# Gelu experts: the low part of every fourth hidden tile moves from GpSimd to VectorE

## The chip, the cores and the metric

One core of a Trainium2 chip (trn2) runs the whole program: four sequences of 1024 tokens, one after the other, in one launch. The metric is the device time of that launch in microseconds, the median of several runs. It was 2116.76 us before the change (three runs, 2116.47 to 2118.14).

## The reference, cut to what matters

The reference is a tower of five layers over `x` of 4 x 1 x 1024 x 64: a token mixer, attention with relative positions, causal attention with SwiGLU experts, a cosine attention that keeps the 64 nearest keys, and Gelu experts. The change lies in the last:

```python
def _L1_ffn_ref(x, Wg, bg, W1, b1, W2, b2):
    ...
    gate_logits = xf @ Wg + bg
    top_w, top_i = jax.lax.top_k(gate_logits, TOP_K)
    top_w = jax.nn.softmax(top_w, axis=-1)
    w_dense = jnp.sum(jax.nn.one_hot(top_i, E, dtype=xf.dtype) * top_w[..., None], axis=1)
    out = jnp.zeros_like(xf)
    for e in range(E):
        h = jax.nn.gelu(xf @ W1[e] + b1[e], approximate=False)
        out = out + w_dense[:, e:e + 1] * (h @ W2[e] + b2[e])
```

There are E = 8 experts of 256 hidden features, and `xf` of one sequence is 1024 x 64.

## The kernel before

The kernel keeps the activations on chip and goes through the layers A (token mixer), B, C (attentions), M (SwiGLU experts), D (cosine attention) and E (Gelu experts) for each sequence; a barrier of all engines ends a sequence. Each engine has its program written out by hand, in its own block, and the engines meet at counting semaphores (`wait_ge`, `then_inc`).

Products are made in a reduced format, fp32r. To keep float32 accuracy, the kernel splits a number into a high part, rounded to that format, and a low part, the rest, and multiplies both.

The Gelu experts work on the transposed activations: 16 blocks of 128 hidden features (`NG` = 16) times 2 halves of 512 tokens give 32 tiles of 128 x 512, tile n holding block n % 16 of half n // 16. Tile n passes through five steps:

- up, TensorE (`up_e`, L1025 and L1026): two matmuls into half a PSUM bank pair `S`, four tiles ahead of the rest;
- Gelu, ScalarE (L1533): from `S` into `activated`, three slots;
- gate product, VectorE (L2111): `activated` times the gate of the tile's expert, which TensorE has spread over all partitions in a PSUM bank `R` (`spread`, L1202, one for two tiles), into `hidden`, three slots;
- high part, ScalarE (`hidden_hi`, L1452, which calls `copy`, L1343): `hidden` rounded into `probsT[:, 0]`, `SPLIT` = 3 slots;
- low part, GpSimd (`hidden_lo`, L950): `hidden` minus the high part into `probsT[:, 1]`, three slots;

and then down, TensorE (`down`, L1209 and L1213): two matmuls, high part and low part, added up over the 16 blocks of a half in a PSUM bank `C[j]`. With the first block of a half goes a float32 matmul of the gates with the biases (L1212).

The order on each engine is fixed. TensorE's round n holds, for even n, a spread, then down of tile n - 3, then up of tile n + 4. ScalarE's round n holds Gelu n and then the high part of tile n - 1. GpSimd makes the low parts one by one:

```python
for n in range(rounds):
    pool.wait_ge(sem(f"{name}_hi"), n + 1)
    if n:
        pool.wait_ge(sem(f"{name}_lo"), n)
    if n >= SPLIT:
        pool.wait_ge(sem(f"{name}_down"), n - SPLIT + 1)
```

so each waits for its high part, for the low part before it and for the slot to be read. VectorE's gate product n waits for Gelu n, for its spread gate and, by `hidden_free` (L1682), for low part n - 3, which frees its slot of `hidden`. Down n waits for low part n, the high part of tile n + 3 for down n, and Gelu n for gate product n - 3.

In the first three sequences (`more`) the next sequence's token mix is finished within this stage: TensorE has eight small matmuls in rounds 25 to 28 (`mix_out`, L478), and VectorE some steps behind gate products 29 to 31 (L484, L488, L492) and then the first normalisation of the next sequence (L496, L1575, L1576, a power on GpSimd at L505, L510). Behind gate product 20 VectorE adds up the first half's result (`experts_half`, L1688), and at the end the second half's, and the sum over experts goes into `h` (L1693).

The SwiGLU experts (M) use the same functions `hidden_lo`, `hidden_free` and `down` with 24 tiles.

In the profile, tiles have the names of the buffers that they lie in: `hidden` and `activated` are `probs`, `S` is `scores`, `R` is `ring`, `C` is `context`, the weights are `region`.

Of the kernel before, what the change touches and what calls it, by code (L numbers as in the profile page):

```python
# [35 lines left out]
E = 8  # L36
# [9 lines left out]
SPLIT = 3  # L46
# [92 lines left out]
def build(nc, t, out):  # L139
    with ExitStack() as ctx:  # L140
# [5 lines left out]
        def sem(name):  # L146
            if name not in sems:
                sems[name] = spare_sems.pop() if spare_sems else ctx.enter_context(nc.semaphore(name))
            return sems[name]
# [86 lines left out]
        probsT = sb("probsT", [P, 2, SPLIT, HALF], F32R)  # L236
# [49 lines left out]
        def f(ap):  # L286

            return ap.bitcast(F32)
# [63 lines left out]
        threshold, inverse = ([cut[:, k + i, :] for i in range(2)] for k in (14, 16))  # L352
        chosen, beyond = cut[:, 18, :], cut[:, 19, :]
        all_rows = cut[:, 20, 0:1]

        def apart_until(m):

# [489 lines left out]
        for seq in range(B):  # L847
            AD.woven = more = seq < B - 1
            by_vector_rows = BY_VECTOR[more]
            with nc.Block() as block:  # L850
# [89 lines left out]
                @block.gpsimd  # L940
                def _(pool):
                    def hidden_lo(name, rounds):

                        for n in range(rounds):
                            pool.wait_ge(sem(f"{name}_hi"), n + 1)
                            if n:
                                pool.wait_ge(sem(f"{name}_lo"), n)
                            if n >= SPLIT:
                                pool.wait_ge(sem(f"{name}_down"), n - SPLIT + 1)
                            nc.gpsimd.tensor_tensor(probsT[:, 1, n % SPLIT, :], hidden[:, n % 3, :],  # L950
                                                    f(probsT[:, 0, n % SPLIT, :]), ALU.subtract)\
                                .then_inc(sem(f"{name}_lo"), 1)

                    for n in range(len(POWERS) if more else GELU_POWER + 1):
                        if n == 0:

                            nc.gpsimd.memset(f(ones_stack[D:D + 2, :]), 1.0).then_inc(sem("padded"), 1)
                            pool.wait_ge(sem("padded"), 1)
                            nc.gpsimd.memset(f(q1[:, :, T:T + 1]), 0.0).then_inc(sem("padded"), 1)
                            pool.wait_ge(sem("padded"), 2)  # L960
                            pool.wait_ge(sem("kept"), 80)
                            nc.gpsimd.memset(f(q1_more[:, :, T:T + 1]), 0.0).then_inc(sem("padded"), 1)
                            pool.wait_ge(sem("padded"), 3)
                            nc.gpsimd.memset(f(k_content[0:D]), 0.0).then_inc(sem("padded"), 1)
                            pool.wait_ge(sem("padded"), 4)

                            turned = sem("B_prep_turn")
                            for hh in range(1, H):
                                pool.wait_ge(sem("B_prep_dve"), 4 * hh + 2)
                                pool.wait_ge(turned, 2 * hh)  # L970
                                nc.gpsimd.tensor_tensor(b_late_turn[hh], b_q1_turn[hh], b_late_turn[hh], ALU.add)\
                                    .then_inc(turned, 1)
                                pool.wait_ge(turned, 2 * hh + 1)
                                pool.wait_ge(sem("B_prep_act"), 2 * hh + 2)
                                nc.gpsimd.tensor_tensor(b_q1[hh][D:P, 0:T], b_late_turn[hh][D:P, :], f(b_q1[hh][D:P, 0:T]),
                                                        ALU.subtract).then_inc(turned, 1)

                            pool.wait_ge(turned, 2 * H)
                            pool.wait_ge(sem("B_prep"), PREP * H)
                            pool.wait_ge(sem("padded"), 4)  # L980
                            nc.gpsimd.memset(fm2[D:D + 1, :], 1.0).then_inc(sem("padded"), 1)

                            pool.wait_ge(AB.s("scores"), 4 * AB.groups)
                            pool.wait_ge(sem("padded"), 5)
                            nc.gpsimd.memset(f(c_keys[0][D:P, :]), 0.0).then_inc(sem("padded"), 1)  # L985
                            pool.wait_ge(sem("padded"), 6)
                            nc.gpsimd.memset(f(c_keys[1][0:D, :]), 0.0).then_inc(sem("padded"), 1)
                            pool.wait_ge(sem("padded"), 7)
                        pool.wait_ge(sem("power_base"), n + 1)
                        raise_to(n).then_inc(sem("powered"), 1)  # L990
                        if n == SEARCH_POWER:
                            for i, m in enumerate(BY_POOL):
                                pool.wait_ge(sem("D_apart"), apart_until(m))
                                if i:
                                    pool.wait_ge(sem("D_below"), i)
                                nc.gpsimd.tensor_tensor(apart[m], apart[m], apart_far[i], ALU.subtract).then_inc(sem("D_below"), 1)

                        for name, power, rounds in (("M", SWIGLU_POWER, 2 * NQ), ("E", GELU_POWER, 2 * NG)):
                            if n == power:
                                if name == "E":  # L1000
                                    pool.wait_ge(sem("D_products"), AD.n_products())
                                pool.wait_ge(sem("powered"), n + 1)
                                nc.gpsimd.memset(f(gate_stack), 0.0).then_inc(sem(f"{name}_cleared"), 1)
                                pool.wait_ge(sem(f"{name}_cleared"), 1)
                                hidden_lo(name, rounds)
# [3 lines left out]
                def _(pe):  # L1009
# [195 lines left out]
                    def down(name, m, per_half, weights):  # L1205

                        j, q = m // per_half, m % per_half
                        pe.wait_ge(sem(f"{name}_lo"), m + 1)
                        mm(C[j][:], weights[:, q, :], probsT[:, 0, m % SPLIT, :], start=(q == 0), stop=False,  # L1209
                           skip_group_check=True)  # L1210
                        if name == "E" and q == 0:
                            mm(C[j][0:D, :], b2e[:], fm2[0:E, half(j)], start=False, stop=False, skip_group_check=True)  # L1212
                        mm(C[j][:], weights[:, q, :], probsT[:, 1, m % SPLIT, :], start=False,  # L1213
                           stop=(q == per_half - 1), skip_group_check=True).then_inc(sem(f"{name}_down"), 1)
# [333 lines left out]
                def _(dve):  # L1548
# [127 lines left out]
                    def gates_lo(name):  # L1676
                        for j in range(2):
                            dve.wait_ge(sem(f"{name}_gates_hi"), j + 1)
                            v.tensor_tensor(gate_stack[D // 2:D // 2 + E, half(j)], C[j][0:E, :],
                                            f(gate_stack[0:E, half(j)]), ALU.subtract).then_inc(sem(f"{name}_gates_lo"), 1)  # L1680

                    def hidden_free(name, n):  # L1682
                        if n >= 3:
                            dve.wait_ge(sem(f"{name}_lo"), n - 2)

                    def experts_half(name, j):
                        dve.wait_ge(sem(f"{name}_sum_copied"), j + 1)
# [416 lines left out]
                    step(v.reciprocal(gs[:, 0], gs[:, 0]))  # L2104
                    v.tensor_tensor(gates[:], gates[:], e_bcast(gs[:, 0]), ALU.mult).then_inc(sem("E_gates"), 1)
                    gates_lo("E")
                    for n in range(2 * NG):
                        dve.wait_ge(sem("E_activated"), n + 1)
                        dve.wait_ge(sem("E_spread_gate"), n // 2 + 1)
                        hidden_free("E", n)  # L2110
                        v.tensor_tensor(hidden[:, n % 3, :], activated[:, n % 3, :], R[n // 2 % 2][:], ALU.mult)\  # L2111
                            .then_inc(sem("E_hidden"), 1)
                        if n == NG + SPLIT + 1:
                            experts_half("E", 0)
                        elif more and n == 2 * NG - 3:
                            dve.wait_ge(sem("A_out"), 1)
                            before_step(rectified_low())
                        elif more and n == 2 * NG - 2:
                            dve.wait_ge(own, n_own[0])
                            before_step(rectified())  # L2120
                        elif more and n == 2 * NG - 1:
                            dve.wait_ge(own, n_own[0])
                            step(sum_over_features(shift, f_tok[:]))
# [126 lines left out]
```

## Time and profile before

| | us |
|---|---|
| median of three runs | 2116.76 |
| lowest, highest | 2116.47, 2118.14 |
| the profiled execution, its own time | 2118.36 |
| its span in the trace | 2116.6 |
| TensorE matmuls, busy | 1615.6 (76%) |
| VectorE, busy | 1563.5 (74%) |
| ScalarE, busy | 1176.3 (56%) |
| GpSimd, busy | 494.1 (23%) |

The mean granted clock of TensorE was 0.838 of full speed. Busy shares are means over the whole span, which holds four passes through six unlike stages; the Gelu experts take some 52 us of each pass, from the first gate product (546.93 us in the first sequence) to the addition into `h`. Engines: PE is TensorE, PEld its weight loads, DVE VectorE, ACT ScalarE, POOL GpSimd.

### The profile page before, as it was taken

What the parts mean: (1) busy time and instruction counts of PE and PEld (TensorE: products, weight loads), DVE (VectorE), ACT (ScalarE), POOL (GpSimd) and SP (SyncE); (2) the same over time, 40 slices, a digit from 0 to 9 for tenths busy, and PEclk for the clock granted to TensorE, in tenths of its full rate; (3) what the DMA queues carried; (4) which work ended last, traced back from release to release, by engine and by line L of the source; (5) the groups of instructions that cost most, each with busy time, mean ns of one, the idle gap of its engine ahead of it and who ended that gap; (6) DMA issues with size and microseconds to landing.
All of it is one profiled execution on the core that took longest, in us unless ns stands there. A gap on an engine that the chain in (4) does not pass through costs nothing. (4 is left out here: it accounts for less than half of the span.)

```text
span 2116.6 us, 22644 instructions
## 1 busy us (share of the span) xinstructions
PE 1615.6 (76%) x7488; PEld 1161.1 (55%) x7488; DVE 1563.5 (74%) x2684; ACT 1176.3 (56%) x2066; POOL 494.1 (23%) x366
## 2 busy tenths in 40 slices
PE   4579888874868978874787987887487897887078
PEld 2358656633547856651555875664255685665054
DVE  5279886787468977778656988778846798767864
ACT  3147464574636737456463755556654573745647
POOL 5220101510541000421082000050145101024107
PEclk9779888887978979877886997898787897988588
DMA  7340200020042010003005020001103302001000
GB/s 288 95 115 12 92 1 6 21 102 28 6 99 65 23 76 1 6 29 111 10 11 144 19 95 1 6 17 64 70 0 79 89 11 90 1 1 60 1 10 6
DMA packets 33849, 103.58 MB, mean 49 GB/s; under 512 B 9114, under 2 KB 17628, under 8 KB 30253
## 3 DMA queue, kind: packets, MB, share of 16 engines
q1 hardware_dynamic: 32672, 99.07, 15.2%
q10 hardware_dynamic: 1053, 3.01, 0.4%
q8 instruction: 59, 0.97, 0.2%
q14 instruction: 65, 0.53, 0.1%
HBM read 67.27 MB, written 9.31 MB: 36 GB/s over the span
## 5 line engine op out<-in xcount | busy, mean ns | idle before, releaser
L836 DVE TENSOR_TENSOR probsT<-ring,probsT 128x512 fp32r<-128x512 f32 (+3 forms) x512 | 323.0, 637 | 94.8 <-ACT probsT L830 93.9
L830 ACT ACTIVATE probsT<-ring 128x512 fp32r<-128x512 f32 (+3 forms) x512 | 284.4, 557 | 183.3 <-PE ring L805 181.8
L805 PE MATMUL ring<-columns_sb,probs 128*128 128x128 f32 x1856 | 316.1, 288 | 60.4 <-ACT probs L1512 31.6
L950 POOL TENSOR_TENSOR probsT<-probs,probsT 128x512 fp32r<-128x512 f32 x224 | 291.0, 1299 | 185.4 <-ACT probsT L1343 168.8
L805 PEld LDWEIGHTS ring<-columns_sb,probs 128*128 128x128 f32 x1856 | 233.3, 147 | 145.1 <-DVE probsT L836 49.9
L1356 ACT ACTIVATE probs<-scores,nmax 128x1024 f32<-128x1024 f32 (+7 forms) x256 | 236.6, 924 | 72.9 <-DVE nmax L1593 72.9
L1593 DVE TENSOR_REDUCE nmax<-scores 128x1 f32<-128x1024 f32 (+7 forms) x256 | 252.2, 987 | 12.6 <-PE scores L1169 7.0
L505 POOL TENSOR_TENSOR st<-st,exponents 128x8 f32<-128x8 f32 (+2 forms) x36 | 53.9, 1500 | 755.9 <-DVE st L1875 358.9
L818 PE MATMUL context<-probsT,v_pad 128*128 128x512 f32 x448 | 199.9, 447 | 0.0
L1343 ACT ACTIVATE probsT<-probs 128x512 fp32r<-128x512 f32 x224 | 141.5, 632 | 87.8 <-PE context L1213 51.1
L821 PE MATMUL context<-probsT,v_pad 128*128 128x512 f32 x448 | 171.8, 384 | 5.9 <-DVE probsT L836 5.9
L2111 DVE TENSOR_TENSOR probs<-probs,ring 128x512 f32<-128x512 f32 x128 | 87.1, 687 | 85.2 <-PE ring L1202 54.4
L1025 PE MATMUL scores<-rounded,region 128*128 128x512 f32 x320 | 139.1, 435 | 9.6 <-DVE probs L1920 5.8
L1026 PE MATMUL scores<-rounded,region 128*128 128x512 f32 x320 | 135.5, 423 | 0.0
L1209 PE MATMUL context<-probsT,region 128*128 128x512 f32 x224 | 103.5, 462 | 26.2 <-POOL probsT L950 25.2
L1494 ACT ACTIVATE unread<-probs,cut 128x1024 f16<-128x1024 f32 x76 | 86.3, 1137 | 32.3 <-DVE cut L2004 25.9
L1166 PE MATMUL scores<-q_late,q 128*128 128x512 f32 (+1 forms) x192 | 76.0, 456 | 33.9 <-ACT probs L1356 23.6
L821 PEld LDWEIGHTS context<-probsT,v_pad 128*128 128x128 f32 x448 | 87.4, 195 | 11.6 <-DVE probsT L836 11.4
L985 POOL MEMSET q_late<- 64x1024 f32 x4 | 3.8, 948 | 383.9 <-PE ring L1118 383.9
L1213 PE MATMUL context<-probsT,region 128*128 128x512 f32 x224 | 93.4, 417 | 0.0
L818 PEld LDWEIGHTS context<-probsT,v_pad 128*128 128x128 f32 x448 | 88.7, 198 | 1.8 <-ACT probsT L830 0.8
L1278 PE MATMUL scores<-exponents,cut 128*1 128x1 f32 x8 | 0.8, 164 | 113.3 <-DVE cut L2046 113.3
(403 smaller groups left out, 3695.2 us busy)
## 6 DMA issues: line engine op xcount, KB each, us to landing
region<-kept_m_hi SPq DMA_DIRECT2D x4, 2304.0 KB, 11.8
region<-kept_e_hi SPq DMA_DIRECT2D x4, 2048.0 KB, 9.4
region<-kept_m_lo SPq DMA_DIRECT2D x4, 1536.0 KB, 6.6
a_gate<-in_gateT SPq DMA_DIRECT2D x12, 512.0 KB, 3.5
halves<-in_gateT SPq DMA_DIRECT2D x12, 512.0 KB, 4.4
q_late<-q SPq DMA_DIRECT2D x16, 256.0 KB, 4.1
region<-kept_e_lo SPq DMA_DIRECT2D x4, 1024.0 KB, 4.8
region<-region SPq DMA_DIRECT2D x12, 256.0 KB, 4.5
```

Of the source, the lines that this page charges most:

```text
L805: ins = nc.tensor.transpose(R[k % 2][:, chunk(a)], probs[:, x % 2, a, chunk(j)], ident[:])
L818: nc.tensor.matmul(C[x % 2][:, w:HALF], values(x, j), probsT[:, 0, m % SPLIT, w:HALF], start=(x < 2 and j == 0), stop=False, skip_group_ch ...
L821: nc.tensor.matmul(C[x % 2][:, w:HALF], values(x, j), probsT[:, 1, m % SPLIT, w:HALF], start=False, stop=(x >= self.groups - 2 and j == last),
L830: nc.scalar.activation(probsT[:, 0, m % SPLIT, w:HALF], R[k % 2][:, w:HALF], ACT.Copy)\
L836: nc.vector.tensor_tensor(probsT[:, 1, m % SPLIT, w:HALF], R[k % 2][:, w:HALF], f(probsT[:, 0, m % SPLIT, w:HALF]), ALU.subtract).then_inc ...
L950: nc.gpsimd.tensor_tensor(probsT[:, 1, n % SPLIT, :], hidden[:, n % 3, :], f(probsT[:, 0, n % SPLIT, :]), ALU.subtract)\
L1025: mm(bank, hi, x_stack[:, half(j)], start=True, stop=False)
L1026: return mm(bank, lo, x_stack[:, half(j)], start=False, stop=True)
L1209: mm(C[j][:], weights[:, q, :], probsT[:, 0, m % SPLIT, :], start=(q == 0), stop=False, skip_group_check=True)
L1343: return fn(dst, src, ACT.Copy)
L1356: fn(probs[:, g % 2, a, 0:w], att.bank("S", x, 0)[:, 0:w], ACT.Exp, bias=nmax[:, x:x + 1], accum_out=rsum[:, x:x + 1])\
L1593: v.tensor_reduce(nmax[:, n:n + 1], att.bank("S", n, 0)[:, 0:width], X, ALU.max, negate=True)\
```

## The change

Of the 32 tiles of a stage, those with n % 4 == 1 (1, 5, ..., 29) get their low part from VectorE, behind the gate product of the next tile. GpSimd leaves them out, and they count on a semaphore of their own, `E_lo_vector`. Down and `hidden_free` wait on the semaphore that belongs to their tile. Nothing changes for M, for the slots, or for the order of matmuls and of ScalarE's work.

```diff
+        def lo_by_vector(name, n):
+            return name == "E" and n % 4 == 1
+
+        def lows_until(name, n, vector):
+            return sum(lo_by_vector(name, m) == vector for m in range(n + 1))
...
                         for n in range(rounds):
+                            if lo_by_vector(name, n):
+                                continue
                             pool.wait_ge(sem(f"{name}_hi"), n + 1)
                             if n:
-                                pool.wait_ge(sem(f"{name}_lo"), n)
+                                pool.wait_ge(sem(f"{name}_lo"), lows_until(name, n - 1, False))
...
                         j, q = m // per_half, m % per_half
-                        pe.wait_ge(sem(f"{name}_lo"), m + 1)
+                        vector = lo_by_vector(name, m)
+                        pe.wait_ge(sem(f"{name}_lo_vector" if vector else f"{name}_lo"), lows_until(name, m, vector))
...
                         if n >= 3:
-                            dve.wait_ge(sem(f"{name}_lo"), n - 2)
+                            vector = lo_by_vector(name, n - 3)
+                            dve.wait_ge(sem(f"{name}_lo_vector" if vector else f"{name}_lo"), lows_until(name, n - 3, vector))
...
+                    def low_of_hidden(n):
+                        dve.wait_ge(sem("E_hi"), n + 1)
+                        if n >= SPLIT:
+                            dve.wait_ge(sem("E_down"), n - SPLIT + 1)
+                        v.tensor_tensor(probsT[:, 1, n % SPLIT, :], hidden[:, n % 3, :], f(probsT[:, 0, n % SPLIT, :]),
+                                        ALU.subtract).then_inc(sem("E_lo_vector"), 1)
+
                     for n in range(2 * NG):
...
                         v.tensor_tensor(hidden[:, n % 3, :], activated[:, n % 3, :], R[n // 2 % 2][:], ALU.mult)\
                             .then_inc(sem("E_hidden"), 1)
+                        if n and lo_by_vector("E", n - 1):
+                            low_of_hidden(n - 1)
```

VectorE's order at the beginning of the stage, in the first three sequences, before (`v_d` is the stack of gates, L2111 the gate products, `halves` the first half's result):

```order
L1679 TENSOR_TENSOR v_d<-context,v_d 8x512 [waits E_gates_hi] x2
L2111 TENSOR_TENSOR probs<-probs,ring 128x512 [waits E_spread_gate,E_activated] x3
L2111 TENSOR_TENSOR probs<-probs,ring 128x512 [waits E_lo,E_spread_gate,E_activated] x18
L1688 TENSOR_TENSOR halves<-context,halves 64x512 [waits E_sum_copied]
L2111 TENSOR_TENSOR probs<-probs,ring 128x512 [waits E_lo,E_spread_gate,E_activated] x9
L484 TENSOR_SCALAR sq<-context,columns_sb 128x512 [waits A_out]
```

and now (L2132 is the gate product, L2125 the low part, L1690 what was L1679):

```order
L1690 TENSOR_TENSOR v_d<-context,v_d 8x512 [waits E_gates_hi] x2
L2132 TENSOR_TENSOR probs<-probs,ring 128x512 [waits E_spread_gate,E_activated] x3
L2125 TENSOR_TENSOR probsT<-probs,probsT 128x512 [waits E_hi]
L2132 TENSOR_TENSOR probs<-probs,ring 128x512 [waits E_lo,E_spread_gate,E_activated]
L2132 TENSOR_TENSOR probs<-probs,ring 128x512 [waits E_lo_vector,E_spread_gate,E_activated]
L2132 TENSOR_TENSOR probs<-probs,ring 128x512 [waits E_lo,E_spread_gate,E_activated] x2
L2125 TENSOR_TENSOR probsT<-probs,probsT 128x512 [waits E_down,E_hi]
L2132 TENSOR_TENSOR probs<-probs,ring 128x512 [waits E_lo,E_spread_gate,E_activated]
```

Behind gate products 2, 6, 10, ... 30 stands a low part, those of tiles 1, 5, 9, ... 29.

GpSimd's order in the same stage, before (L1003 clears the stack of gates ahead of the stage, L505 is the power behind it):

```order
L1003 MEMSET v_d 128x1024 [waits powered,D_products]
L950 TENSOR_TENSOR probsT<-probs,probsT 128x512 [waits E_hi,E_cleared]
L950 TENSOR_TENSOR probsT<-probs,probsT 128x512 [waits E_lo,E_hi] x2
L950 TENSOR_TENSOR probsT<-probs,probsT 128x512 [waits E_down,E_lo,E_hi] x29
L505 TENSOR_TENSOR st<-st,exponents 128x8 [waits power_base]
```

and now (L1013, L960 and L513 are the same three):

```order
L1013 MEMSET v_d 128x1024 [waits powered,D_products]
L960 TENSOR_TENSOR probsT<-probs,probsT 128x512 [waits E_hi,E_cleared]
L960 TENSOR_TENSOR probsT<-probs,probsT 128x512 [waits E_lo,E_hi]
L960 TENSOR_TENSOR probsT<-probs,probsT 128x512 [waits E_down,E_lo,E_hi] x22
L513 TENSOR_TENSOR st<-st,exponents 128x8 [waits power_base]
```

Of 32 low parts 24 are left.

## Rows read from the trace of the kernel before

**Rows 1.** The page, part 1: each engine's busy time, share of the span, instructions.
```profile
PE 1615.6 (76%) x7488; PEld 1161.1 (55%) x7488; DVE 1563.5 (74%) x2684; ACT 1176.3 (56%) x2066; POOL 494.1 (23%) x366
```
**Rows 2.** Timeline of GpSimd, merged, first and last sequence: start, us, engine, line, count.
```profile
548.42 8.42 POOL L950 TENSOR_TENSOR probsT<-probs,probsT 128x512 fp32r<-128x512 f32 x6 [17.69 <-ACT probsT L1343]
557.27 37.10 POOL L950 TENSOR_TENSOR probsT<-probs,probsT 128x512 fp32r<-128x512 f32 x26 [0.42 <-ACT probsT L1343]
...
2063.97 45.43 POOL L950 TENSOR_TENSOR probsT<-probs,probsT 128x512 fp32r<-128x512 f32 x32 [15.87 <-ACT probsT L1343]
```
**Rows 3.** Groups by line, 548.4 to 594.4: busy us, mean ns, idle before, releasers.
```profile
L950 POOL TENSOR_TENSOR probsT<-probs,probsT 128x512 fp32r<-128x512 f32 x32 | 41.5, 1298 | 22.1 <-ACT probsT L1343 18.1
L2111 DVE TENSOR_TENSOR probs<-probs,ring 128x512 f32<-128x512 f32 x30 | 20.5, 687 | 20.2 <-PE ring L1202 12.6 <-POOL probsT L950 5.6 <-ACT probs L1533 1.7
```
**Rows 4.** Timeline of all engines, first sequence, 553.1 to 555.5, TensorE and ScalarE.
```profile
553.16 0.39 PE L1209 MATMUL context<-probsT,region 128*128 128x512 f32 x1
...
554.30 0.62 ACT L1343 ACTIVATE probsT<-probs 128x512 fp32r<-128x512 f32 x1
...
555.03 0.40 PE L1026 MATMUL scores<-rounded,region 128*128 128x512 f32 x1
...
555.40 0.62 ACT L1343 ACTIVATE probsT<-probs 128x512 fp32r<-128x512 f32 x1
```
**Rows 5.** Timeline of VectorE, end of the stage, first sequence.
```profile
590.01 0.69 DVE L2111 TENSOR_TENSOR probs<-probs,ring 128x512 f32<-128x512 f32 x1
...
591.54 1.71 DVE L496 TENSOR_TENSOR xc<-f_tok,st 128x512 f32<-128x512 f32 x1
593.28 1.64 DVE L1575 TENSOR_TENSOR sq<-xc 128x512 f32<-128x512 f32 x1
...
597.60 0.69 DVE L510 TENSOR_TENSOR sq<-xc,st 128x512 f32<-128x512 f32 x1 [0.61 <-POOL st L505]
```
**Rows 6.** GpSimd's last two low parts there: timeline, then each alone (ns min/median/max, start).
```profile
591.43 2.94 POOL L950 TENSOR_TENSOR probsT<-probs,probsT 128x512 fp32r<-128x512 f32 x2
...
L950 POOL TENSOR_TENSOR probsT<-probs,probsT x1: 1273/1273/1273, 591.4 to 591.4; 128x512 fp32r<-128x512 f32 x1
...
L950 POOL TENSOR_TENSOR probsT<-probs,probsT x1: 1537/1537/1537, 592.8 to 592.8; 128x512 fp32r<-128x512 f32 x1
```
**Rows 7.** Timeline of TensorE, first sequence: around the bias product, and the token mix.
```profile
572.88 0.49 PE L1209 MATMUL context<-probsT,region 128*128 128x512 f32 x1 [0.23 <-POOL probsT L950]
...
574.30 0.50 PE L1213 MATMUL context<-probsT,region 128*128 128x512 f32 x1
...
582.01 0.56 PE L478 MATMUL context<-projections_sb,fm 65*128 65x64 f32 x4
```
**Rows 8.** Timeline of VectorE: some gate products of the first three sequences.
```profile
546.93 1.28 DVE L2111 TENSOR_TENSOR probs<-probs,ring 128x512 f32<-128x512 f32 x2 [0.67 <-PE ring L1202]
...
554.58 0.69 DVE L2111 TENSOR_TENSOR probs<-probs,ring 128x512 f32<-128x512 f32 x1 [0.82 <-PE ring L1202]
...
575.60 0.69 DVE L2111 TENSOR_TENSOR probs<-probs,ring 128x512 f32<-128x512 f32 x1 [1.95 <-PE ring L1202]
...
1055.71 1.29 DVE L2111 TENSOR_TENSOR probs<-probs,ring 128x512 f32<-128x512 f32 x2 [0.66 <-PE ring L1202]
...
1064.90 1.28 DVE L2111 TENSOR_TENSOR probs<-probs,ring 128x512 f32<-128x512 f32 x2 [2.03 <-PE ring L1202]
...
1099.11 0.69 DVE L2111 TENSOR_TENSOR probs<-probs,ring 128x512 f32<-128x512 f32 x1
...
1560.82 1.28 DVE L2111 TENSOR_TENSOR probs<-probs,ring 128x512 f32<-128x512 f32 x2 [0.67 <-PE ring L1202]
```
**Rows 9.** Windows: stretch, its us, busy us (count) by engine, granted clock, DMA.
```profile
551.00:554.00 3.00, 3.00 (x13) 2.31 (x13) 1.28 (x2) 2.06 (x5) 2.72 (x3) 1.00 0.00 0
1055.70:1059.70 4.00, 2.97 (x10) 1.21 (x8) 2.66 (x4) 3.27 (x6) 2.35 (x2) 1.00 0.00 0
1059.70:1062.70 3.00, 3.00 (x9) 2.17 (x9) 1.12 (x2) 1.60 (x4) 2.72 (x3) 0.65 0.00 0
```

## The prediction

> **What bounds the kernel now.** I read the page's busy times first. GpSimd is busy 23% of the span [rows 1], which would make any relief of it worthless; but that is a mean over stages, so the question is what it does in the stage of the change. The timeline of GpSimd alone answers it: in the Gelu experts of the first sequence its 32 low parts stand in two unbroken runs, 6 and 26 long, with one hole of 0.42 us, and in the last sequence all 32 stand in one run of 45.43 us [rows 2]. With the gap of 0.13 us that lies between two (below), that is (45.43 + 0.13) / 32 = 1.424 us a tile. The grouped lines of the same stretch show the others waiting: VectorE's gate product fills 20.5 us and idles 20.2 us in front of them [rows 3]. Part of that idle time is put down to TensorE, but TensorE has itself been held for a low part. So the stage runs at GpSimd's pace, 4 x 1.424 = 5.70 us for four tiles.
>
> What the others would need for four tiles, if nothing held them:
> - TensorE: 18 matmuls of 512 columns (2 gate spreads, 8 down, 8 up). In a stretch without waits nine start in 553.16 to 555.03, so 8 steps in 1.87 us, 0.234 us each [rows 4]: 4.21 us.
> - ScalarE: a Gelu and a rounded copy a tile. Two copies start 1.10 us apart with a Gelu between [rows 4]: 4.40 us.
> - VectorE: four gate products of 0.687 us [rows 3]: 2.75 us.
>
> **The change part by part.** Tiles 1, 5, ... 29 of 32 go to VectorE, 8 a stage, 32 in the run.
>
> *GpSimd loses 8 instructions a stage.* Each was worth its place in the run, 1.424 us; a group of four falls from 5.70 to 3 x 1.424 = 4.27 us.
>
> *VectorE gains 8, and their price is not that of a gate product.* A gate product reads one operand from PSUM. The new subtraction reads both from SBUF, and the nearest rows for that are the two full-size operations behind the last gate product [rows 5]: L496 took 1.71 us and L1575 1.64 us, while L510, the same size and also from SBUF, took 0.69 us. The difference is GpSimd: it was in a low part during the first two and had none during the third. L496 began at 591.54, while a low part of 1.273 us was running that began at 591.43 and so ended at 592.70 [rows 6]. L496 ended 0.55 us behind that, at 593.25. So VectorE waited for the running instruction and then did its own work. The next low part took 1.537 us and ended at 591.43 + 2.94 = 594.37, so it began at 592.84, 0.13 us behind its forerunner. It was lengthened by 0.26 us, though VectorE was still at work for 0.41 us of it.
>
> The Trainium skill (SBUF — State Buffer, Who interferes with whom) says of this pair that a VectorE instruction with two SBUF inputs and a GpSimd instruction that reads SBUF exclude each other, the later one being blocked until the first has finished. On VectorE's side the trace agrees (1.71 against 0.69 us); on GpSimd's side the rule would make the lengthening the whole 0.41 us, where the row shows 0.26. By the rule the group below would be 0.15 us longer, and with some 15 groups that count the gain about 2 us smaller. The measurement decides, and I go on with 0.26.
>
> So a moved part costs between 0.69 and 1.72 us on VectorE, and I take 1.72, since GpSimd is in a low part nearly all the time. A group of four then takes GpSimd 4.27 + 0.26 = 4.53 us and VectorE 2.75 + 1.72 = 4.47 us; TensorE's 4.21 and ScalarE's 4.40 stand below that. GpSimd remains the longest by a hair, and **a group of four goes from 5.70 to 4.53 us, 1.17 us less**. The bounds: 4.40 us (ScalarE) if the port cost nothing, and 4.53 us plus handovers if the four engines, now within 8% of each other, wait for each other.
>
> *The new wait.* VectorE waits for the rounded copy of tile n behind gate product n+1. That copy stands in ScalarE's order directly behind the Gelu which product n+1 needs, so both begin together and the wait is about nothing. What is queued behind it is product n+2, and behind that ScalarE's copy n+2 and GpSimd's low part n+2. Meanwhile GpSimd has part n+1, so it has work. Buffers and matmul order are unchanged; the extra wait instructions are covered by the 0.1 us and more between VectorE's operations. No DMA is moved or added.
>
> *How much of a stage runs in such groups.*
> - Tiles 0 to 7: nothing gained. There TensorE comes up late (the bias product, below).
> - Tiles 8 to 19: three groups, 3 x 1.17 = 3.5 us.
> - Tiles 20 to 31, first three sequences: from gate product 20 (575.60) to the last (590.01) takes 14.41 us now [rows 5, 8]. TensorE's own work there is 12 x 4.5 x 0.234 = 12.64 us, less the 8 up matmuls that the last four rounds lack (1.87), plus four rounds of the token mix at 0.6 us each (2.4) [rows 7]. The bias product of the second half also falls there: it puts the two down matmuls around it 1.42 us apart [rows 7], 1.2 us over a step. Together about 14.3 us. TensorE takes over as the bound and only 0.1 us is gained.
> - The same tiles in the last sequence, without the mix: 2.75 groups x 1.17 = 3.2 us, less the 1.2 us of the bias product, which GpSimd's backlog covers today and will not then: 2.0 us.
> - Behind the last product, first three sequences: L496 and L1575 are both held by a low part [rows 5]. With GpSimd one tile ahead of now, I expect only one to be held: 1.64 - 0.69 = 0.95 us. In the last sequence, whose end is the last low part itself: that begins 2.83 us behind the last gate product now (592.84 against 590.01) [rows 5, 6]; product and copy alone would let it begin after 1.4 us: 1.4 us.
>
> First sequence: 3.5 + 0.1 + 0.95 = 4.5 us. Last: 3.5 + 2.0 + 1.4 = 6.9 us. The second and third have a stretch at the lower clock near their beginning: in the first sequence 1.00 was granted there, in the second 0.65, behind 4 us in which TensorE was busy for 2.97 [rows 9]. So part of that stretch ran at 1.2 GHz, the rest at 2.4. Gate product 6 is then 9.19 us behind the first one instead of 7.65 (1064.90 - 1055.71 against 554.58 - 546.93), but the last only 43.40 instead of 43.08 [rows 5, 8]: GpSimd's backlog swallowed 1.2 us, and with less backlog it won't. 4.5 - 1.2 = 3.3 us each.
>
> **Sum:** 4.5 + 3.3 + 3.3 + 6.9 = 18.0 us. The profiled execution took 2118.36 us (span 2116.6), which gives 2100.4; it stands 1.6 us over the median of 2116.76, so my number is **2098.8 us**.
>
> **The rivals.**
> 1. *TensorE's clock takes more of it.* Now that TensorE is close to the bound, a stretch at the lower clock costs what the early one cost, 1.54 us at product 6 [rows 8]. One more such stretch in each stage: 4 x 1.5 = 6 us, 2105. Two or three would bring it to no change. For: stretches at 0.65 occur in two stages of four. Against: TensorE will stand idle less than now, and in the first sequence 1.00 was granted from the start, beside all its waits [rows 9].
> 2. *Slower: VectorE loses the port twice.* If a moved part were held by low part n-1 and then by n+1 as well, GpSimd would stand still until product n+2 (0.69), copy n+2 (0.63) and their handovers were through, 1.4 us: 4.53 + 1.4 = 5.93 us a group, 0.23 more than now. Six groups a stage, four stages: 5.5 us slower, 2122. It decides where low part n+1 starts before the moved part does. Against: part n+1 needs copy n+1, which needs product n+1, behind which the moved part follows at once; and L496, waiting, did go ahead of the next low part [rows 5, 6]. L1575, in turn, was passed by a low part already waiting.
> 3. *The port costs nothing:* groups of 4.40 us, 0.13 less x about 15: 2097; with no lower clock in the early tiles either, 2094.5.
> 4. *The gain is moved, not kept.* The stages between begin at another point of the clock's changes. The first to the second and the second to the third gate-product start, which enclose like work, lie 508.78 and 505.11 us apart [rows 8]: such shifts are worth up to 3.7 us each, either way.
> 5. *The change does not do what it says:* the order of instructions shows 24 low parts left on GpSimd and the moved ones behind products 2, 6, ...; nothing left of this.
>
> **How the numbers follow.** A measurement of this kernel can tell about 0.2%, 4.2 us. Chances: my forecast, with its spread by rival 4, 0.62; rival 1 0.20 (a quarter of it ending within 0.2%); rival 2 0.06; rival 3 0.08; the rest, 0.04, no change, because some handover that I don't see takes it all. Faster by over 0.2%: 0.62 + 0.15 + 0.08 = 0.85; within 0.2%: 0.09; slower: 0.06. The range reaches from rival 3 with one favourable shift (2094.5 - 3.7, so 2091) to rival 1 with most of an unfavourable one (2105 + 3, so 2108).
>
> **What would show it.** In the profile after: 96 low parts on GpSimd and 32 on VectorE in this stage, the latter 1.1 to 1.7 us long; GpSimd's neighbours about 1.54 us; four gate products in 4.5 us from tile 8 on; the first-to-last distance of gate products 39 to 40 us instead of 43.1 to 43.4. Wrong: groups still at 5.7 us (then something other than GpSimd's count paced them), VectorE's parts at 0.69 us (no port), or a stage shorter as said but a span that isn't.

## The result, and the profile after

The changed kernel took 2093.36 us (median of 4 runs, 2089.70 to 2097.09) against 2117.45 us of the kernel before on the same chip (4 runs): 24.1 us less, a ratio of 0.9883 with a 95% interval of 0.9862 to 0.9905. It is faster, as forecast, inside the range, and by 6 us more than the 18.0 us of the sum. The profiled execution took 2089.70 us with a span of 2087.9; the one of before stands at 2118.36.

A stage below is the time from its first gate product (start) to the addition into `h` (end), and a group is four gate products, from start to start. By sequence, in us, from the gate products' starts in the two traces:

| | first | second | third | last |
|---|---|---|---|---|
| product 0 to 8, before, after | 10.08, 9.88 | 11.30, 9.87 | 11.32, 9.89 | 10.06, 11.31 |
| 8 to 20 | 18.59, 15.85 | 17.67, 15.62 | 17.65, 15.59 | 18.34, 15.62 |
| 20 to 31 | 14.42, 13.80 | 14.43, 13.80 | 14.46, 13.81 | 14.44, 12.94 |
| 31 to the end of the stage | 9.00, 8.05 | 9.01, 8.04 | 9.01, 8.04 | 8.18, 6.19 |
| stage | 52.09, 47.58 | 52.41, 47.33 | 52.44, 47.33 | 51.02, 46.06 |

The four stages are together 208.0 us before and 188.3 after, 19.7 us shorter. The rest lies outside of them, and a section below is about it.

The groups by line in the second sequence's stage, 1044.2 to 1086.3 (columns as in [rows 3]):

```profile
L960 POOL TENSOR_TENSOR probsT<-probs,probsT 128x512 fp32r<-128x512 f32 x24 | 31.2, 1299 | 26.8 <-ACT probsT L1354 25.5
L2132 DVE TENSOR_TENSOR probs<-probs,ring 128x512 f32<-128x512 f32 x32 | 21.6, 684 | 11.8 <-PE ring L1212 10.2 <-ACT probs L1544 1.6
L1220 PE MATMUL context<-probsT,region 128*128 128x512 f32 x32 | 14.1, 440 | 3.2 <-POOL probsT L960 3.0
```

GpSimd's 24 parts now have idle time in front of them that ScalarE's copies end (most of it lies ahead of the stage's first part), and no gate product waits for a low part any more; in [rows 3] 5.6 us were put down to that. TensorE's down products (L1220) still wait for GpSimd's parts, for 3.0 us. GpSimd's timeline shows the holes that [rows 2] did not have:

```profile
1059.46 2.72 POOL L960 TENSOR_TENSOR probsT<-probs,probsT 128x512 fp32r<-128x512 f32 x2 [0.19 <-ACT probsT L1354]
1062.77 4.16 POOL L960 TENSOR_TENSOR probsT<-probs,probsT 128x512 fp32r<-128x512 f32 x3 [0.59 <-ACT probsT L1354]
1067.39 1.27 POOL L960 TENSOR_TENSOR probsT<-probs,probsT 128x512 fp32r<-128x512 f32 x1 [0.45 <-ACT probsT L1354]
```

The group of products 12 to 16 takes 4.61 us (they start at 14.94 and 19.55 in the second sequence), of which GpSimd works 3 x 1.424 = 4.27; its neighbours take 5.06 (8 to 12) and 5.94 us (16 to 20, with the bias product). A part of the middle group in the timeline of all engines, around the moved part of tile 13:

```profile
1061.26 0.69 DVE L2132 TENSOR_TENSOR probs<-probs,ring 128x512 f32<-128x512 f32 x1 [0.58 <-PE ring L1212]
...
1061.87 0.87 DVE L2125 TENSOR_TENSOR probsT<-probs,probsT 128x512 fp32r<-128x512 f32 x1
1062.07 0.63 ACT L1354 ACTIVATE probsT<-probs 128x512 fp32r<-128x512 f32 x1
1062.24 0.50 PE L1220 MATMUL context<-probsT,region 128*128 128x512 f32 x1
...
1062.66 0.68 DVE L2132 TENSOR_TENSOR probs<-probs,ring 128x512 f32<-128x512 f32 x1
1062.77 4.16 POOL L960 TENSOR_TENSOR probsT<-probs,probsT 128x512 fp32r<-128x512 f32 x3 [0.59 <-ACT probsT L1354]
...
1063.37 0.64 ACT L1354 ACTIVATE probsT<-probs 128x512 fp32r<-128x512 f32 x1
```

Product 14 (1061.26) waited for its gate from TensorE. The moved part follows it, copy 14 runs beside, GpSimd takes up part 14 when that copy ends, and product 15 (1062.66) starts behind the moved part. No engine is busy throughout; four engines of nearly the same load wait for each other in turn.

The moved parts took from 0.68 to 1.49 us, half of them at most 0.76, where 1.1 to 1.7 us were forecast; their count is 32, as forecast:

```profile
L2125 DVE TENSOR_TENSOR probsT<-probs,probsT x32: 684/760/1489, 545.5 to 2077.7; 128x512 fp32r<-128x512 f32 x32
```

The long ones are those that met a running part of GpSimd, and there the pair looks as in [rows 5, 6]. In the timeline of both engines:

```profile
1056.28 1.30 POOL L960 TENSOR_TENSOR probsT<-probs,probsT 128x512 fp32r<-128x512 f32 x1
...
1056.89 1.23 DVE L2125 TENSOR_TENSOR probsT<-probs,probsT 128x512 fp32r<-128x512 f32 x1
...
1057.80 1.47 POOL L960 TENSOR_TENSOR probsT<-probs,probsT 128x512 fp32r<-128x512 f32 x1 [0.23 <-ACT probsT L1354]
```

GpSimd's part ended at 57.58, VectorE's 0.54 us later at 58.12, and the part that GpSimd began in between, at 57.80, took 1.47 us.

Behind the last product, L504 and L1586 are what L496 and L1575 were in [rows 5]. Only the first is still held:

```profile
1083.51 0.67 DVE L2132 TENSOR_TENSOR probs<-probs,ring 128x512 f32<-128x512 f32 x1
...
1085.01 1.72 DVE L504 TENSOR_TENSOR xc<-f_tok,st 128x512 f32<-128x512 f32 x1
1086.77 0.69 DVE L1586 TENSOR_TENSOR sq<-xc 128x512 f32<-128x512 f32 x1
```

### The profile page after: what moved, and what is told of

It reads as the page before. It is cut to its first block and busy times, and to the rows that moved or that the text cites. A ratio compares the mean times of both kernels' runs of the same rounds, so it can differ in the third digit from the quotient of the medians.

```text
span 2087.9 us, 22640 instructions
## 1 busy us (share of the span) xinstructions
PE 1585.3 (76%) x7488; PEld 1151.3 (55%) x7488; DVE 1583.4 (76%) x2716; ACT 1173.1 (56%) x2066; POOL 452.9 (22%) x334
## 5 line engine op out<-in xcount | busy, mean ns | idle before, releaser
L960 POOL TENSOR_TENSOR probsT<-probs,probsT 128x512 fp32r<-128x512 f32 x192 | 250.0, 1302 | 203.8 <-ACT probsT L1354 197.0
L513 POOL TENSOR_TENSOR st<-st,exponents 128x8 f32<-128x8 f32 (+2 forms) x36 | 53.9, 1501 | 759.8 <-DVE st L1887 360.4
L2132 DVE TENSOR_TENSOR probs<-probs,ring 128x512 f32<-128x512 f32 x128 | 86.6, 684 | 48.2 <-PE ring L1212 38.3
L1220 PE MATMUL context<-probsT,region 128*128 128x512 f32 x224 | 96.7, 432 | 20.9 <-POOL probsT L960 19.7
L1176 PE MATMUL scores<-q_late,q 128*128 128x512 f32 (+1 forms) x192 | 76.0, 455 | 33.8 <-ACT probs L1367 23.7
L1224 PE MATMUL context<-probsT,region 128*128 128x512 f32 x224 | 90.5, 404 | 0.0
L1544 ACT ACTIVATE probs<-scores,columns_sb 128x512 f32<-128x512 f32 x128 | 86.8, 678 | 0.1
```

## The experiments

Each is an edit of the changed kernel, whose rule is `n % 4 == 1`; the name in brackets is used below. The time behind each is its median, with the ratio to the kernel before on the same chip and its interval.

**Nobody makes the eight parts** [nobody] (GpSimd still leaves them out, VectorE has no new operation; down and `hidden_free` wait for the high part instead). The last part of the edit:

```diff
-                        if n and lo_by_vector("E", n - 1):
-                            low_of_hidden(n - 1)
```

> The low parts of tiles 1, 5, ... 29 are made by nobody: GpSimd leaves them out, VectorE doesn't have them, and down uses what lies in the slot (this leaves their low parts out of the result). It splits the change in its two halves. A stage is the time from the first gate product to the end of the addition into h; it was 52.1 to 52.4 us before and is 47.3 to 47.6 us with the change in the first three sequences. Theory (GpSimd's number of low parts set the pace, and VectorE's new operations now take back a part of it, by blocking the gate product behind them): a group of four tiles falls from 4.61 to ScalarE's 4.40 us or a little above, so 45.5 to 46.5 us a stage, 4 to 7 us less in all than the change, about 2087 to 2090 us. Rival A (the gain was GpSimd's, and VectorE's operations cost nothing, since TensorE and ScalarE are the bound now): 47.3 us again, and about 2093 us. Rival B (the gain lies outside of this stage): stage near 47 us but a total that follows neither.

2097.03 us, 0.9912 (0.9895 to 0.9930); stages 47.19, 46.85, 46.88 and 46.00 us. So VectorE's eight operations cost 0.4 to 0.5 us in each of the first three stages and 0.1 in the last, and in the whole time nothing that can be seen. My theory's 45.5 to 46.5 us fell; rival A is nearer, although its 47.3 us were missed too. The group of 12 to 16 does take 4.39 us without them, and ScalarE's timeline says why. Between these two rows lie three more copies and four Gelus, none with an idle time in front:

```profile
1060.23 0.63 ACT L1354 ACTIVATE probsT<-probs 128x512 fp32r<-128x512 f32 x1
...
1064.63 0.63 ACT L1354 ACTIVATE probsT<-probs 128x512 fp32r<-128x512 f32 x1
```

Four tiles in 4.40 us is the figure of [rows 4] for ScalarE alone. But the next group takes 6.15 us, where the change has 5.94, so product 20 comes at 25.43 us, against 25.49. The two traces, first the change and then this run, show what stands between:

```profile
1062.77 4.16 POOL L960 TENSOR_TENSOR probsT<-probs,probsT 128x512 fp32r<-128x512 f32 x3 [0.59 <-ACT probsT L1354]
...
1066.99 0.50 PE L1220 MATMUL context<-probsT,region 128*128 128x512 f32 x1 [0.23 <-POOL probsT L960]
```

```profile
1060.94 4.14 POOL L960 TENSOR_TENSOR probsT<-probs,probsT 128x512 fp32r<-128x512 f32 x3 [0.82 <-PE context L1224]
...
1065.14 0.49 PE L1220 MATMUL context<-probsT,region 128*128 128x512 f32 x1 [0.23 <-POOL probsT L960]
```

In both, GpSimd has the parts of tiles 14 to 16 in one run, TensorE's down product of tile 16 waits for the end of that run, and behind it come the bias product and the gate of product 20. The run begins 18.55 us into the stage in the change and 18.52 here; what releases it differs (a copy, a down product), and why both come at the same time is not shown. The same wait stands at tile 8, behind the run of tiles 6 to 8. So with 24 parts GpSimd's runs of three still hold the stage at these places.

**One operand from PSUM** [psum] (the moved operations keep their place and waits, and read the gate's bank in place of `hidden`; the low parts of these tiles are not the reference's).

```diff
-                        v.tensor_tensor(probsT[:, 1, n % SPLIT, :], hidden[:, n % 3, :], f(probsT[:, 0, n % SPLIT, :]),
+                        v.tensor_tensor(probsT[:, 1, n % SPLIT, :], R[(n + 1) // 2 % 2][:], f(probsT[:, 0, n % SPLIT, :]),
```

> VectorE's new operations stay, with their waits and their place, but take one operand from the gate's PSUM bank instead of hidden in SBUF (the low parts of these tiles are therefore not the reference's). So the time in VectorE's queue stays and the second SBUF operand goes. If sharing SBUF with GpSimd is what lengthens them: each takes 0.69 us, none 0.87 to 1.5 us as now, no low part of GpSimd takes over 1.32 us, and the stage falls towards that of the kernel in which nobody makes them, by 0.3 to 1 us against 47.3 us. If the length comes from something else (waits, the engine's queue): lengths of 0.8 to 1.5 us as now and the stage at 47.3 us.

2095.98 us, 0.9895 (0.9874 to 0.9917). The lengths are as expected; the moved operations of the run, then GpSimd's parts of the second sequence:

```profile
L2125 DVE TENSOR_TENSOR probsT<-ring,probsT x32: 683/684/684, 551.5 to 2084.1; 128x512 fp32r<-128x512 f32 x32
...
L960 POOL TENSOR_TENSOR probsT<-probs,probsT x24: 1266/1293/1305, 1052.2 to 1091.3; 128x512 fp32r<-128x512 f32 x24
```

With one SBUF operand none is lengthened on either side, so the second SBUF operand is the cause. But the first three stages stay at 47.58, 47.29 and 47.29 us, where I had expected 0.3 to 1 us less: the group of 12 to 16 falls to 4.32 to 4.42 us, and the next one takes it back (6.13 to 6.23). The lengthening is real and costs nothing here. The last stage took 46.74 us, 0.7 more than the change's, with a granted clock of 0.50 behind its last product.

**Half of it** [eighth], n % 8 == 1, four tiles a stage.

> Half of the change: tiles 1, 9, 17, 25 (n % 8 == 1), four a stage. Theory (each low part taken from GpSimd is worth 1.42 us less the 0.26 us by which its neighbour grows, as long as GpSimd is the bound): groups with a moved part fall to about 4.6 us, groups without stay at 5.70, so a stage of 49.3 to 50 us in the first three sequences, and 10 to 13 us less than before in all, 2104 to 2108 us. Rival (GpSimd's count is not what paced the stage, the change only shifted clock stretches): no stage between, either 52 us or 47.5 us.

2107.58 us, 0.9954 (0.9940 to 0.9968); stages 50.06, 50.53, 50.55 and 49.24 us. The total is as expected, the first three stages are 0.1 to 0.55 us over. The second to the fourth have a low clock near their beginning (0.59 to 0.70 granted). GpSimd's count sets the time as long as it is the longest.

**Twice as much** [other], n % 2 == 0, sixteen tiles a stage, in two separate series.

> Twice the change: every even tile, 16 a stage on VectorE and 16 on GpSimd. Theory (the four engines are now within 10% of each other and the shared SBUF access matters only while GpSimd is busy): GpSimd needs 2 x 1.42 = 2.85 us for four tiles and stands idle half the time, so VectorE's parts mostly take 0.69 to 1.0 us and VectorE needs 2.75 + 2 x 0.9 = 4.5 us; with ScalarE's 4.40 us the group stays at 4.4 to 4.7 us. A stage of 45.5 to 47.5 us, a total of 0 to 7 us below the change. Rival (every part on VectorE costs the 1.72 us of the rows before): 2.75 + 3.44 = 6.19 us a group, more than the 5.70 us of before; stage 53 us and up, total 2118 us and up.

> Every even tile on VectorE once more, beside the changed kernel's two medians of 2093.4 us. Stages of 45.7 us (42.2 in the last sequence; up to 1.5 us more where TensorE's clock is low at the beginning), 180 to 182 us together against 188.2. If the time outside of the stages scatters as so far (1901 to 1910 us): a median of 2083 to 2091 us, below the change's. Rival (what the stage gains, the stages between lose): 2093 us.

2089.95 us, 0.9867 (0.9849 to 0.9885), and 2089.83 us, 0.9863 (0.9841 to 0.9885). Stages 45.69, 47.05, 45.65 and 42.20 us, and 47.04, 45.60, 45.62 and 42.08; the 47 us are those with a low clock at the beginning. Groups take 4.39 us. GpSimd now rests after each part, and VectorE's parts meet at most its last 0.2 us:

```profile
1560.78 1.30 POOL L960 TENSOR_TENSOR probsT<-probs,probsT 128x512 fp32r<-128x512 f32 x1 [0.90 <-ACT probsT L1354]
1562.97 1.30 POOL L960 TENSOR_TENSOR probsT<-probs,probsT 128x512 fp32r<-128x512 f32 x1 [0.90 <-ACT probsT L1354]
...
L2125 DVE TENSOR_TENSOR probsT<-probs,probsT x64: 676/700/755, 548.1 to 2078.7; 128x512 fp32r<-128x512 f32 x64
```

None is over 0.76 us, where the prediction took 1.72 for each. The stages are together 7.8 us shorter than the change's (180.5 us, mean of the two), the medians 3.5 us: 2085.47 to 2090.86 in eight runs, 2089.63 to 2097.40 in the change's eight. It looks the better version, but 3.5 us is under the 0.2% that can be told.

**Nobody makes the sixteen** [other, none] (the same, with VectorE's operations left out and their low parts missing).

> As the kernel with every even tile on VectorE, but nobody makes the low parts of the even tiles (they are left out of the result). Theory (with 16 parts moved ScalarE's two operations a tile are the bound, 4.40 us for four tiles, and VectorE's parts lie beside them): groups of 4.39 us again, stages of 45.0 to 45.8 us, no gain from taking VectorE's parts away. Rival (VectorE's parts still cost): groups of 4.2 us (TensorE) and stages of 44.5 us or less.

2085.57 us (2 runs), 0.9847 (0.9821 to 0.9873); stages 44.76, 44.75, 44.72 and 41.90 us. Groups stay at 4.39 us and gate product 20 comes at 23.7 us in both, so up to there VectorE's parts lie beside ScalarE's work. From there on they cost 0.9 us in the stages with the token mix (45.65 against 44.74), where I had expected no gain from taking them away, and 0.2 to 0.3 in the last one (42.1 and 42.2 against 41.9 us).

**All thirty-two by VectorE** [all], none by GpSimd.

> All 32 low parts of the stage by VectorE, none by GpSimd. Theory (a part on VectorE is lengthened by nothing but a running GpSimd part): all take 0.69 us, also L1586 behind the stage, which took 1.64 us before; VectorE then has 8 operations of 0.61 us from start to start in a group, 4.9 us, and becomes the bound: stages of 47.5 to 49 us in the first three sequences, 2094 to 2103 us, so most of the gain with GpSimd left idle. Rival (two SBUF operands cost more by themselves): parts of 0.87 us and up, groups of 6.2 us or more, slower than before, 2120 us and up.

2097.60 us, 0.9907 (0.9883 to 0.9931); stages 48.5 us three times, 46.02 in the last.

```profile
L2125 DVE TENSOR_TENSOR probsT<-probs,probsT x128: 676/682/693, 547.8 to 2087.2; 128x512 fp32r<-128x512 f32 x128
```

Products and parts alternate every 0.60 us, 4.80 us a group. So two SBUF operands cost nothing by themselves, and VectorE alone is faster than GpSimd alone was.

**Another tile of the four** [tile2], n % 4 == 2.

> Eight tiles a stage again, but 2, 6, ... 30 instead of 1, 5, ... 29. Theory (the number of parts left on GpSimd decides, and which tiles they are hardly matters): groups of 4.4 to 4.7 us, stages of 46.5 to 47.6 us, a median within 5 us of the change's. Rival (the place decides: tile 1 is at the start of the stage, where GpSimd isn't late yet, so moving it gains nothing, and moving a late tile gains more): stages of 46 us or less and 2086 to 2090 us.

2092.95 us, 0.9894 (0.9866 to 0.9922); stages 46.99, 46.67, 46.70 and 45.17 us. The count decides; the choice of tile is worth 0.6 us in the first three stages and 0.9 in the last, which the whole time doesn't show. Its moved parts are the longer ones (median 1.07 us against 0.76 in the change), and the stage is shorter all the same.

**One product later** [later]: the moved part of tile n behind gate product n + 2.

```diff
-                        if n and lo_by_vector("E", n - 1):
-                            low_of_hidden(n - 1)
+                        if n >= 2 and lo_by_vector("E", n - 2):
+                            low_of_hidden(n - 2)
```

> The same eight tiles, but each moved part stands behind the gate product after the next (n + 2) instead of the next (n + 1). Theory (the moved part is on a loop of four engines, and TensorE takes the down products in order): the part ends 1.1 us later, more than the 0.75 us that now lie between its end and its down product, so TensorE waits about 0.4 us and more in each group, and what follows it, product n + 3 and ScalarE, waits as well; groups of 5 us and more, stages of 48.5 to 50.5 us, 2098 to 2108 us. Rival (VectorE's operations cost nothing wherever they stand, as the kernel without them suggests): 47.3 us and 2093 to 2097 us.

2108.97 us, 0.9966 (0.9956 to 0.9976); stages 51.15, 50.91, 53.38 and 50.43 us, so more than expected was lost: 70 to 80% of the stage's gain in the first two sequences. The last two have a low clock near their beginning (0.72 and 0.74 granted over their first 12 and 13 us), and the third is slower than before. The moved parts, and who waited for them in the run:

```profile
L2125 DVE TENSOR_TENSOR probsT<-probs,probsT x32: 683/1247/1785, 550.2 to 2097.8; 128x512 fp32r<-128x512 f32 x32
...
  PEld context L1220: 24.4, 23
  PE context L1220: 14.4, 12
```

In the changed kernel 1.0 us of such waits stand there, 4 times. The operations are the same; TensorE, which takes the down products in order, now gets them too late. A part of that is the length: the parts meet GpSimd more often (median 1.25 us, and six of GpSimd's parts a stage take 1.53 to 1.73 us). How much the place costs without it is not shown; no run has this place with one operand from PSUM.

**No bias product** [no bias] (L1212 of before is left out, and the biases with it; on the changed kernel).

```diff
-                        if name == "E" and q == 0:
-                            mm(C[j][0:D, :], b2e[:], fm2[0:E, half(j)], start=False, stop=False, skip_group_check=True)
```

> The changed kernel without the float32 bias product in front of each half (the biases of the second layer are left out of the result). Theory (TensorE stands 1.1 to 1.2 us longer for it in each half, and with GpSimd's backlog gone nothing covers that): gate products 4 to 8 come about 1 us earlier, product 20 another 1 us, stages of 45.0 to 45.7 instead of 47.3 us in the first three sequences. Rival (another engine covers it, GpSimd or ScalarE): 46.8 to 47.3 us.

2090.59 us (2 runs), 0.9871 (0.9844 to 0.9898); stages 46.04, 45.88, 45.87 and 43.16 us. Gate product 4 comes at 4.36 instead of 5.55 us and product 20 at 23.6 instead of 25.5, but 1.45 to 1.54 us a stage is what remains in the first three, less than expected: more than half of the first 1.2 us is gone by product 8, and products 20 to 31 take 0.4 us more (14.2 for 13.8). Which engine holds them there is not shown.

**The changed kernel again.**

> The changed kernel once more, on the chip of the three kernels beside it. Its first comparison gave 24.1 us less by the medians, while the four stages of the profiled runs together are only 19.7 us shorter (208.0 against 188.3 us). Theory (the other 4.4 us are scatter of the places where TensorE's clock changes, outside of the stage): stages of 46.0 to 48.5 us again, their sum 188 to 190, and a median anywhere in 2090 to 2098. Rival (the change also shortens work outside of the stage): the median again 4 us and more below what the stages give, 2093 or less.

2093.42 us, 0.9887 (0.9859 to 0.9916); stages 47.59, 47.30, 47.27 and 45.99 us, together 188.2. The stages come out the same to 0.1 us. The median does too, so it does not decide against the rival: 23.9 us less than before, where the stages give 19.8. The next section weighs it.

## The time outside of the stages

A profiled execution's own time less its four stages, in us: before 1910.4; the change 1901.4 and 1905.1; nobody 1901.7, psum 1907.9, eighth 1906.7, other 1908.8 and 1910.0, other, none 1909.3, all 1905.4, tile2 1907.2, later 1902.6, no bias 1908.7. The work there is the same in all thirteen. They scatter over 9 us, and before stands at the upper end beside `other`, which has moved twice as many parts as the change. Already the first gate product, ahead of which the work is the same, starts between 542.4 and 549.0 us.

The windows between the first stage and the second, of before and then of the change, show with what it goes (columns as in [rows 9]):

```profile
599.00:1055.70 456.70, 357.64 (x1709) 262.08 (x1710) 354.02 (x618) 253.54 (x451) 70.32 (x50) 0.83 0.16 49
```

```profile
590.60:1044.20 453.60, 353.96 (x1709) 259.64 (x1710) 354.36 (x617) 253.63 (x451) 70.39 (x50) 0.85 0.16 49
```

The same 1709 matmuls, 3.1 us less, and a granted clock of 0.85 instead of 0.83. Over the thirteen executions it goes the same way: the three with 1901 to 1903 us have a mean granted clock of 0.845 to 0.847, those with 1905 to 1908 us 0.842 to 0.844, and those with over 1908 us 0.838 to 0.842. So of the 28.7 us between the two profiled executions 9.0 lie outside, and of the 24.1 us between the medians some 4.4. That these go with the clock is seen, not shown: no experiment moved the stretches by themselves, and one run of the change with 0.849 took 2097.09 us, the longest of its four. Whether the change favours them by a little (its two medians are equal) stays open; `other` does not, as its medians are 26.7 and 27.6 us below before's and its stages 27.4 and 27.6.

## Why the prediction held where it did, and where not

- *GpSimd set the pace, and eight parts less shorten the stage:* held. Four parts gave 7.6 us in the stages, eight 19.7, sixteen 27.5.
- *A moved part costs 1.72 us on VectorE and 0.26 us on GpSimd:* mis-sized. Half of them took 0.76 us or less, since they began when GpSimd's part was nearly over or done, and one or two parts of GpSimd a stage were lengthened, to 1.37 to 1.57 us. Without any lengthening (psum) the first three stages are the same.
- *GpSimd remains the longest, 4.53 us a group:* the figure is near the measured 4.61, its reason failed. GpSimd works 4.27 us of it. ScalarE's 4.40, which I had listed as a bound from below, holds where the moved parts are left out (nobody), hardly meet GpSimd (other), or are not lengthened (psum, 4.32 to 4.42). So the 0.2 us above it are the lengthening (0.87 for 0.68 us in the middle group), not handovers, and without it the next group takes the 0.2 us back.
- *Tiles 8 to 19, three groups of 1.17 us, 3.5 us:* mis-sized. Products 8 to 20 gained 2.7 us in the first and last sequence, 2.05 in the second and third. The group of 12 to 16 gained 1.09 to 1.12; 16 to 20, with the bias product, 0.96 to 0.99; and 8 to 12 gained 0.6 to 0.7 or nothing (5.05 us before and 5.06 after in the second sequence). The moved part that met GpSimd there is not the reason, as 8 to 12 is as long without it (nobody, 5.04 and 5.35 us); the step that failed is that all three groups would run at 4.53 us, and by the traces of the change and of nobody the groups 8 to 12 and 16 to 20 wait for GpSimd's run of three. The prediction charged the bias product to tiles 20 to 31, but [rows 7] have it ahead of product 20 (575.60 in [rows 8]).
- *Tiles 20 to 31, 0.1 us with the mix, 2.0 without:* 0.6 and 1.5. With the mix TensorE is busy for 13.0 of the 13.8 us, so it is nearly the bound; but VectorE's parts are on the path too, as it takes 13.2 us without them (nobody).
- *Behind the last product, 0.95 and 1.4 us:* 0.95 to 0.97, as worked out, and 1.99.
- *The second and third sequence lose 1.2 us to a low clock near the beginning:* failed. The low stretch was not there, and was in the last sequence instead. At the places of [rows 9], second and last sequence of the change:

```profile
1048.20:1051.20 3.00, 3.00 (x13) 2.22 (x13) 1.29 (x2) 2.06 (x5) 2.21 (x2) 1.00 0.00 0
2042.80:2045.80 3.00, 3.00 (x8) 2.19 (x8) 0.61 (x2) 1.30 (x3) 2.04 (x2) 0.55 0.00 0
```

TensorE was busy for 2.96 of the 4 us in front of both, so where such a stretch falls could not be read from before. The change's second execution has it in the last sequence too. Its price was near: the last sequence reaches product 8 at 11.31 us, 1.4 behind the others, for the 1.2 of the forecast.
- *The sum by sequence, 4.5, 3.3, 3.3 and 6.9 us:* the stages gave 4.5, 5.1, 5.1 and 5.0. That the first agrees is luck: its tiles 8 to 19 gave 0.8 us less, its first eight 0.2 and its tiles 20 to 31 0.5 us more.
- *Rival 4, shifts of the stages between:* the larger part of the error, and in our favour: 18.0 forecast, 19.7 from the stages, 24.1 in all.
- *Rival 2, VectorE loses the port twice:* not seen in this kernel. With the part a product later, parts held once, up to 1.79 us, and TensorE's waits came near it: 51 us a stage.

## What to carry to other kernels

An engine at 23% of the span can be the bound of a stage: look for instructions without a hole between them, and move as many as bring it under the next engine. Here that was not the end: eight parts a stage bring GpSimd to 4.27 us a group, under ScalarE's 4.40, and sixteen gained 7.8 us more in the stages, as three parts in a run still made TensorE wait. A price read where two engines collide (1.72 us) need not hold after the change, since the change alters how often they meet; bound it, and ask by an experiment that leaves the operation out whether it is on the path at all. Where the moved operation stands in its new engine's order can be worth more than leaving it out: 3.6 us a stage against 0.4 here, longer parts included.

## What the runs showed of the hardware that I had not expected

The blocked GpSimd part is lengthened by a little less than VectorE still has to run by the trace: 0.26 of 0.41 us in [rows 5, 6], 0.18 of 0.32 in the pair at 1057.80 (1.47 against the 1.29 us median). In eight of the traces 53 such parts, with at least 0.15 us of VectorE's operation to come, are lengthened by 0.13 to 0.17 us less than that. A VectorE part that waited ends 0.54 to 0.55 us behind GpSimd's in both pairs, against 0.69 us alone. So each side has some 0.15 us of its own time outside of the exclusion.

The Trainium skill (SBUF — State Buffer, Who interferes with whom) has the access that the two engines share as an exclusive lock, under which the later one is blocked. The order of events agrees; the last 0.15 us don't.
